# One block for the first experts and the second attention of a two-layer transformer kernel

**Profile.** The page is one execution under the profiler, slowest core; times in us unless marked ns, Lnnn a source line. Parts: engine busy times, 40 slices in busy tenths (PEclk is TensorE's granted clock), DMA queues, the critical chain, the costliest instruction groups (busy, mean ns, idle before and its releaser), DMA issues. The chain is left out here.

```text
span 1468.9 us, 23084 instructions
## 1 busy us (share of the span) xinstructions
PE 1385.1 (94%) x7248; PEld 914.2 (62%) x7248; DVE 777.2 (53%) x2162; ACT 657.4 (45%) x1443; POOL 549.8 (37%) x719
## 2 busy tenths in 40 slices
PE   7779999989995999998899999999999999999997
PEld 4456666757663777776444444444544677667886
DVE  7557777756821333332577677677656386521111
ACT  3446666653331232332466666666666203332221
POOL 0177878750771000003355645634434101223111
PEclk9989999999996999999999999999999999999999
DMA  7786464503664898987723211210010342112450
GB/s 254 229 235 198 149 203 157 180 16 116 236 235 162 281 285 280 285 282 254 248 62 104 65 56 67 79 58 29 30 58 1 58 173 72 40 38 84 148 166 25
DMA packets 176501, 209.31 MB, mean 142 GB/s; under 512 B 25285, under 2 KB 149993, under 8 KB 176400
## 3 DMA queue, kind: packets, MB, share of 16 engines
q1 hardware_dynamic: 141328, 153.93, 33.2%
q10 hardware_dynamic: 26624, 33.56, 6.3%
q0 software_dynamic: 8448, 20.55, 4.2%
HBM read 125.57 MB, written 84.97 MB: 143 GB/s over the span
## 5 line engine op out<-in xcount | busy, mean ns | idle before, releaser
L1219 POOL TENSOR_SCALAR a_prob<-a_prob,a_recip 128x512 f32<-128x512 f32 x256 | 174.9, 695 | 210.5 <-DVE a_recip L1352 210.0
L1420 ACT ACTIVATE a_prob<-a_ps_s,a_nmax 128x512 f32<-128x512 f32 x256 | 174.2, 686 | 89.5 <-DVE a_nmax L1347 79.5
L565 ACT ACTIVATE a_pT<-a_ps_t 128x512 f32<-128x512 f32 x256 | 150.3, 601 | 101.3 <-PE a_ps_t L505 91.9
L485 POOL TENSOR_SCALAR a_low<-a_low,a_nmax 128x512 f32<-128x512 f32 x256 | 174.1, 697 | 56.4 <-DVE a_nmax L542 56.2
L1347 DVE TENSOR_REDUCE a_nmax<-a_ps_s 128x1 f32<-128x512 f32 x256 | 163.8, 682 | 49.3 <-PE a_ps_s L1265 49.0
L1274 PEld LDWEIGHTS a_ps_t<-c_ident,a_prob 128*128 128x128 f32 x1024 | 109.9, 141 | 103.9 <-issue 62.4
L505 PE MATMUL a_ps_t<-c_ident,a_low 128*128 128x128 f32 x1024 | 155.3, 274 | 1.6 <-POOL a_low L485 1.6
L505 PEld LDWEIGHTS a_ps_t<-c_ident,a_low 128*128 128x128 f32 x1024 | 129.1, 142 | 25.7 <-POOL a_low L485 4.1
L1274 PE MATMUL a_ps_t<-c_ident,a_prob 128*128 128x128 f32 x1024 | 140.8, 280 | 3.8 <-POOL a_prob L1219 3.4
L1056 DVE COPY e_xT<-e_ps_x 128x512 f32<-128x512 f32 x64 | 44.3, 692 | 185.2 <-PE e_ps_x L972 185.2
L983 PE MATMUL e_ps_h<-e_xT,e_w 128*128 128x256 f32 x512 | 130.9, 400 | 3.1 <-DMA e_w<-in_L_ffn_w 1.1
(11 more groups left out here) (282 smaller groups left out, 2142.0 us busy)
## 6 DMA issues: line engine op xcount, KB each, us to landing
scratch_xe<-a_blank SPq DMA_DIRECT2D x36, 512.0 KB, 4.7
e_rows<-scratch_xe SPq DMA_DIRECT2D x64, 256.0 KB, 4.0
e_w<-in_L_ffn_w SPq DMA_DIRECT2D x64, 256.0 KB, 2.9
scratch_y<-e_y ACTq DMA_DIRECT2D x64, 256.0 KB, 3.9
e_w<-in_L_ffn_w SPq DMA_DIRECT2D x64, 128.0 KB, 3.3
a_kT<-scratch_kT SPq DMA_DIRECT2D x16, 512.0 KB, 3.6
a_v<-scratch_v SPq DMA_DIRECT2D x16, 512.0 KB, 4.5
a_qs<-scratch_qp SPq DMA_DIRECT2D x96, 64.0 KB, 3.1
```

The lines of the kernel that those rows point to most:

```text
L485: nc.gpsimd.tensor_scalar(low[u % LOW][:, :], low[u % LOW][:, :], -1.0, nmax[:, u:u + 1], ALU.mult, ALU.add).then_inc(s["shifted"], 1)
L565: nc.scalar.activation(pT[n % 2][h][:, :, t * P:(t + 1) * P], ps_t[w % TB][:, :].rearrange("p (k s) -> p k s", k=NT), ACT.Exp).then_inc(s[ ...
L1219: nc.gpsimd.tensor_scalar(prob[w % PROBS][:, h, :], prob[w % PROBS][:, h, :], recip[:, 2 * w + h:2 * w + h + 1], 1.0, ALU.mult, ALU.mult). ...
L1420: nc.scalar.activation(prob[u % PROBS][:, h, :], ps_s[u % 2][h][:, :], ACT.Exp, bias=nmax[:, 2 * u + h:2 * u + h + 1], accum_out=total[:, ...
```

**Timings so far.**

| | before |
|---|---|
| median of 3 runs | 1471.08 us (1468.82 to 1471.26) |
| the profiled execution's own time | 1470.88 us |
| span of the profile | 1468.9 us |
| PE busy | 1385.1 us (94%) |
| DVE, ACT, POOL busy | 777.2, 657.4, 549.8 us |
| the experts' last TensorE work ends | about 674.1 us from the span's start |
| the attention's first TensorE work | 678.65 us |
| DMA queues' share between 679 and 709 us | 0.73 in the first 6 us, then 1.02 to 1.07 |

**Reference program.**

```python
x = x + _L0_xattn_ref(_layernorm(x), ctx_1024, ctx_1024, ...)    # 16 heads of 16
x = x + _L0_ffn_ref(_layernorm(x), router_w, w1, w2)             # 64 experts, top 4
x = x + _L1_xattn_ref(_layernorm(x), ctx_1024, ctx_1024, ...)    # 16 heads of 64
# then the second feed-forward, 8 experts and a dense branch

# _L0_ffn_ref
h1 = jnp.einsum('ech,ehf->ecf', buf, w1)
g = jax.nn.silu(h1[..., :I]) * h1[..., I:]
y = jnp.einsum('eci,eih->ech', g, w2)
perm_y = y[expert_id, pos]
out = jnp.zeros((T, h)).at[token_idx].add(perm_y * perm_probs[:, None])

# _L1_xattn_ref
q, k, v = query @ w_q, key @ w_k, value @ w_v
attn = jax.nn.softmax(q @ k.T * scale, axis=-1)
out = (attn @ v) @ w_o
```

**Modification.** The two stage functions now return what they would put into a block, and one block takes both, without a barrier between them. ScalarE no longer waits for the last four stores; GpSimd does, in front of its first gather. The exit with the clearing of semaphores stands behind the routing stage, in front of the experts. Some buffers are allocated in another order, so that what is written early in the attention doesn't lie on what the last experts still read. Indentation is left out of this diff, and so is what only moves with it.

```diff
 def experts0_stage(nc, c, io, d):
...
-        with nc.Block() as block:
+    def programs(block):
             @block.sync
             def _(sp):
...
                 leave(BODIES - 1, DEEP - 1)
-                for i in range(DEEP):
-                    act.wait_ge(s_saved[i], 16 * BODIES + 16)
...
                 gate(BODIES - 1, DEEP - 1)
 
+    return programs, [(s_saved[i], 16 * BODIES + 16) for i in range(DEEP)]
 
-def attention_stage(nc, c, io, d):
+def attention_stage(nc, c, io, d, combined):
...
+        pT = [st.sb("pT0", [P, 2, NT, S])]
+        prob = [st.sb(f"prob{i}", [P, 2, S]) for i in range(PROBS)]
+        pT.append(st.sb("pT1", [P, 2, NT, S]))
         wq = st.sb("wq", [P, KD, HEADS * DH1])
         qT, kT = [st.sb(f"qT{i}", [P, 2, S]) for i in range(2)], [st.sb(f"kT{i}", [P, 2, S]) for i in range(2)]
         v = [st.sb(f"v{i}", [P, NT, W]) for i in range(3)]
-        prob = [st.sb(f"prob{i}", [P, 2, S]) for i in range(PROBS)]
         nmax, total, recip = (st.sb(n, [P, 2 * STEPS]) for n in ("nmax", "total", "recip"))
-        pT = [st.sb(f"pT{i}", [P, 2, NT, S]) for i in range(2)]
...
-        ps_s = [[st.ps(f"s{i}{h}") for h in range(2)] for i in range(2)]
         ps_t = [st.ps(f"t{h}") for h in range(2)]
+        late_s = [st.ps(f"s1{h}") for h in range(2)]
         ps_o, ps_p = st.ps("o"), st.ps("p")
+        ps_s = [[st.ps(f"s0{h}") for h in range(2)], late_s]
...
-        with nc.Block() as block:
+    def programs(block):
...
             @block.gpsimd
             def _(pool):
+                for signal, count in combined:
+                    pool.wait_ge(signal, count)
                 for r in range(R):
                     nc.gpsimd.indirect_dma_start(out=rows[:, r, :], ...
...
         with nc.cleanup_on_exit():
-            for stage in (project_stage, masked_attention_stage, route0_stage, experts0_stage):
+            for stage in (project_stage, masked_attention_stage, route0_stage):
                 stage(nc, c, io, d)
         with ExitStack() as late:
             st = Store(nc, late, "late")
+            c["w1"], c["w2"] = st.sb("w1", [P, KD, I1]), st.sb("w2", [P, KI, D])
+            c["wg"], c["b1"] = st.sb("wg", [P, KD, E1 + 2]), st.sb("b1", [P, KI])
+            experts, combined = experts0_stage(nc, c, io, d)
             c["o1"] = [...
-            c["w1"], c["w2"] = st.sb("w1", [P, KD, I1]), st.sb("w2", [P, KI, D])
-            c["wg"], c["b1"] = st.sb("wg", [P, KD, E1 + 2]), st.sb("b1", [P, KI])
-            attention_stage(nc, c, io, d)
+            attention = attention_stage(nc, c, io, d, combined)
+            with nc.Block() as block:
+                experts(block)
+                attention(block)
             tail_stage(nc, c, io, d, out)
```

More of the change, by code:

```diff
@@ L1080, in attention_stage, with _, turn, first @@
-def attention_stage(nc, c, io, d):
+    def programs(block):
+        @block.sync
+        def _(sp):
+            with sp.Fori(0, BODIES) as body:
+                for i in range(DEEP):
+                    e = body * DEEP + i
+                    sp.wait_ge(s["turned"], e + 1)
+                    sp.dma_start(rows[i][:, :, :], at(x_in, e)).then_inc(s_rows[i], 16)
+                    sp.wait_ge(s["y"], e + 1)
+                    sp.dma_start(w1[i][:, :, :], at(io["L0_ffn_w1"], e).rearrange("(k p) f -> p k f", p=P)).then_inc(s_w[i], 16)
+                    sp.dma_start(w2[i][:, :], at(io["L0_ffn_w2"], e)).then_inc(s_w[i], 16)
+        @block.tensor
+        def _(pe):
+            pe.sem_inc(s["turned"], DEEP)
+            pe.sem_inc(s["y"], DEEP)
+            def turn(body, i):
+                e = body * DEEP + i
+                pe.wait_ge(s_rows[i], body * 16 + 16)
+                pe.wait_ge(s["xT_out"], e + 1)
+                for k in range(KD):
+                    for h in range(HALVES):
+                        last = nc.tensor.transpose(ps_x[i % 2][:, k * CAP0 + h * P:k * CAP0 + (h + 1) * P],
+                                                   rows[i][:, h, k * P:(k + 1) * P], c["ident"][:, :])
+                last.then_inc(s["turned"], 1)
+            def first(body, i):
+                e = body * DEEP + i
+                pe.wait_ge(s_w[i], body * 32 + 32)
+                pe.wait_ge(s["xT_out"], e + 1 + 2)
+                pe.wait_ge(s["gated"], e + 1)
+                for m in range(2):
+                    for k in range(KD):
+                        last = nc.tensor.matmul(ps_h[i % 2][:, m * CAP0:(m + 1) * CAP0], w1[i][:, k, m * I0:(m + 1) * I0],
+                                                xT[i % 2][:, k, :], start=k == 0, stop=k == KD - 1)
+                last.then_inc(s["h"], 1)
+            def second(body, i):
+                e = body * DEEP + i
+                pe.wait_ge(s["gated"], e + 1 + 2)
+                pe.wait_ge(s["y_out"], e + 1)
+                for h in range(HALVES):
+                    last = nc.tensor.matmul(ps_y[i % 2][:, h * D:(h + 1) * D], g[i % 2][:, h * P:(h + 1) * P], w2[i][:, :],
+                                            start=True, stop=True)
+                last.then_inc(s["y"], 1)
+            turn(0, 0)
+            for i in range(DEEP):
+                first(0, i)
+                turn((0, 1)[i == DEEP - 1], (i + 1) % DEEP)
+                if i >= 1:
+                    second(0, i - 1)
+            with pe.Fori(1, BODIES - 1) as body:
+                for i in range(DEEP):
+                    first(body, i)
+                    turn(body + 1 if i == DEEP - 1 else body, (i + 1) % DEEP)
+                    second(body - 1 if i == 0 else body, (i - 1) % DEEP)
+            for i in range(DEEP):
+                first(BODIES - 1, i)
+                if i < DEEP - 1:
+                    turn(BODIES - 1, i + 1)
+                second(BODIES - 2 if i == 0 else BODIES - 1, (i - 1) % DEEP)
+            second(BODIES - 1, DEEP - 1)
+        @block.scalar
+        def _(act):
+            act.sem_inc(s["y_out"], 2)
+            for i in range(DEEP):
+                act.sem_inc(s_saved[i], 16)
+            def silu(body, i):
+                act.wait_ge(s["h"], body * DEEP + i + 1)
+                act.wait_ge(s["gated"], body * DEEP + i + 1)
+                nc.scalar.activation(sg[i % 2][:, :], ps_h[i % 2][:, 0:CAP0], ACT.Silu).then_inc(s["silu"], 1)
+            def leave(body, i):
+                e = body * DEEP + i
+                act.wait_ge(s["y"], e + 1 + DEEP)
+                act.wait_ge(s_saved[i], body * 16 + 16)
+                nc.scalar.copy(y[i][:, :, :], ps_y[i % 2][:, :].rearrange("p (h f) -> p h f", h=HALVES)).then_inc(s["y_out"], 1)
+                act.wait_ge(s["y_out"], e + 1 + 2)
+                act.dma_start(at(y_out, e), y[i][:, :, :]).then_inc(s_saved[i], 16)
+            for i in range(DEEP):
+                silu(0, i)
+                if i >= 1:
+                    leave(0, i - 1)
+            with act.Fori(1, BODIES) as body:
+                for i in range(DEEP):
+                    silu(body, i)
+                    leave(body - 1 if i == 0 else body, (i - 1) % DEEP)
+            leave(BODIES - 1, DEEP - 1)
+        @block.vector
+        def _(dve):
+            dve.sem_inc(s["xT_out"], 2)
+            dve.sem_inc(s["gated"], 2)
+            def xT_copy(body, i):
+                e = body * DEEP + i
+                dve.wait_ge(s["turned"], e + 1 + DEEP)
+                if not (isinstance(body, int) and e < 2):
+                    dve.wait_ge(s["h"], e - 1)
+                nc.vector.tensor_copy(xT[i % 2][:, :, :], ps_x[i % 2][:, :].rearrange("p (k s) -> p k s", k=KD)).then_inc(s["xT_out"], 1)
+            def gate(body, i):
+                e = body * DEEP + i
+                dve.wait_ge(s["silu"], e + 1)
+                dve.wait_ge(s["y"], e + 1 + DEEP - 2)
+                nc.vector.tensor_tensor(g[i % 2][:, :], sg[i % 2][:, :], ps_h[i % 2][:, CAP0:2 * CAP0], ALU.mult).then_inc(s["gated"], 1)
+            xT_copy(0, 0)
+            for i in range(1, DEEP):
+                xT_copy(0, i)
+                gate(0, i - 1)
+            with dve.Fori(1, BODIES - 1) as body:
+                for i in range(DEEP):
+                    xT_copy(body, i)
+                    gate(body - 1 if i == 0 else body, (i - 1) % DEEP)
+            for i in range(DEEP):
+                xT_copy(BODIES - 1, i)
+                gate(BODIES - 2 if i == 0 else BODIES - 1, (i - 1) % DEEP)
+            gate(BODIES - 1, DEEP - 1)
@@ new lines, in programs, with _, load_kv, load_weights @@
+    def programs(block):
+        @block.sync
+        def _(sp):
+            def load_kv(n):
+                if n == KV_EARLY // 4:
+                    kv.wait_saved(sp)
+                if n >= 2:
+                    sp.wait_ge(s["scores"], 2 * PER_ITEM * (n - 1))
+                if n >= 3:
+                    sp.wait_ge(s["pv"], 2 * (n - 2))
+                sp.dma_start(kT[n % 2][:, :, :], d["kT1"][n]).then_inc(s_kv[n % 2], 16)
```

(274 more changed lines are left out.)

385 lines of the change are left out of this document (removed).

**Outcome.** The kernel needs nearly the same time, 0.38% more.

| | before | after |
|---|---|---|
| median, 9 runs each | 1469.07 us (1465.96 to 1471.39) | 1475.00 us (1469.96 to 1479.76) |
| ratio, 95% interval | | 1.0038 (1.0023 to 1.0053) |
| span of the profile | 1468.9 us | 1471.0 us |
| busy PE | 1385.1 us | 1380.5 us |

The change makes the kernel slower, by 0.38%, some 5.6 us. These nine runs of the kernel before include the three shown above.

What follows compares the result with a forecast made beforehand. The chain of last expert store, gathers, last adds, norm and first transposes was taken to bind; 0.3 + 2 - 1, so 1 to 2 us less of 1471.08, gave about 1469.5 us, range 1466 to 1473 us.

Steps and rivals of the forecast that it cites:

- Which chain binds: Boundary from experts to second attention: last store, gathers, last adds, norm and first transposes bind; key and value products end before needed.
- What the earlier start is worth: TensorE's products at the boundary: start about 4.5 us sooner, which alone buys nothing and lengthens the 2.07 us wait.
- When the last store lands: Last expert store beside SyncE's earlier loads: landing at 3.9 to 4.5 us, first gather near 679, gain 0 to 0.5 us.
- The prediction's upper bound for this: Between the last store's landing and first gather: without block exit and semaphore clearing, up to 1.8 us can fall away.
- What the loads give back at the gathers: Last gathers, behind a shorter load backlog: landing of 6.2 us falls to 4 to 5 us, a gain of 1 to 2 us.
- The cleanup: Semaphore clearing and its barrier, moved in front of the experts where nothing hides them: a cost of about 1 us.
- The case on the other side: Boundary: store held back 4 us or more, gathers still 6.2 us, TensorE at half clock: 1474 us; slower by over 0.2%: 0.13.

**Why the prediction was wrong.**

The forecast was 1469.5 us in a range of 1466 to 1473, a small gain or none. Measured were 1475.00 against 1469.07 us, 0.38% slower. The main cause is double. SyncE, freed of the barrier, issues its large loads 14 us earlier, and they hold back the last expert store, on which the gathers wait: from its issue to the first gather 7.59 us pass instead of 4.44. And TensorE, done sooner with its products and served later, stands still for 10.90 us instead of 2.07 and then works at a mean granted clock of 0.58: from the first transposes of the attention to its first scores 9.91 us pass instead of 6.31. The whole stretch from store to scores grew from 44.99 to 50.98 us: 3.15 us by the late gathers and 3.60 by the clock, less 0.76 between gathers and transposes. With SyncE made to wait for the stores, the first cause alone was gone, and the kernel took 1.0019 (1.0003 to 1.0035) of the time before; with TensorE also kept busy by seven needless matmuls, both were gone, and it took 0.9985 (0.9974 to 0.9996).

Point by point:

- **Which chain binds.** The prediction held that the stores, gathers, adds and the norm bind and not the products, so that an earlier start of TensorE lengthens its wait. That was right.
- **What the earlier start is worth.** It was said that this alone buys nothing. This step failed: the sum has no term for what a longer wait does to the clock. The half clock behind it cost 3.60 us, and the prediction named it only in the case that it gave 0.13. With SyncE's loads put behind the stores and TensorE still early, the wait was 7.67 us and the stretch behind the transposes 9.73 us; with the wait also filled down to 1.38 us by needless matmuls the stretch was 6.31 us, the value of before. The clock is at one of two levels, 1.2 or 2.4 GHz, and the rows show the lower one: 3.78 us for matmuls of 1.98 us. The Trainium skill (TensorE: Matmul & The Clock Gate, Part 1) says that the gate follows how busy the array has lately been; the trace agrees, 0.18 us of work in the 11 us before.
- **When the last store lands.** The early loads were seen, but priced at a landing of 3.9 to 4.5 us and a first gather near 679 us, a gain of 0.3 us in the sum. This term was mis-sized most: the gather started at 682.60 us, 7.59 us behind the issue, a loss of 3.15 us. The median of 3.9 us was that of stores beside the experts' loads of 128 and 256 KB; here the last stores ran beside some 4 MB of loads issued in the 10 us before, at a DMA share of 1.05 instead of 0.30, and the last two took 6.7 us to land. With the loads held behind the stores the gather started 3.01 us behind the issue: leaving out the block's exit and the clearing is worth 1.43 us of the 4.44. The prediction's upper bound for this was 1.8 us, though its own rows (679.35 less 677.8) give 1.55. The Trainium skill (DMA: Bandwidth & Descriptors, section Queues, rings and completion order) states that each DMA engine takes the queues with work in turn, packet by packet; the trace agrees, in that both queues moved data between 674 and 678 us, 1.12 and 0.45 MB.
- **What the loads give back at the gathers.** From the first gather to the transposes 1 to 2 us were forecast as gain, and the sum took the full 2; it was 0.76 us (34.24 to 33.48), and the gathers' median landing went only from 6.2 to 5.9 us, not to 4 or 5. The loads left little room, and the products' own results, issued sooner as well, took more than that: between 678 and 707 us SyncE's queue moved 4.49 MB instead of 5.13, and ScalarE's 4.56 instead of 2.99. That this is why the gathers gained so little wasn't tried by itself.
- **The cleanup.** About 1 us in front of the experts was forecast, 0.87 us measured (9.39 instead of 8.52 us from the last scatter to the first load). With the cleanup moved alone, the time was 1.0011 (0.9996 to 1.0025) of before; it is not the main cause, as the kernel that took 0.9985 has it moved as well.
- **The case on the other side.** Stores held back by 4 us or more (by 4.6, 7.59 us against 3.01), gathers that land no faster, and half clock behind a longer wait are what happened, except for the 0.76 us above. But its 1474 us was not worked out: it is 2.9 us over the 1471.08 us that the forecast started from, the half clock alone cost 3.60, and the figure lay outside the stated range. That it comes within 1 us of the measured 1475.00 is luck. The case got 0.13; the two halves were taken for unlikely extras, while both follow from what the diff removes, the barrier that had held back SyncE and TensorE together.

Three things stay open. How often an execution of the kernel before also meets half clock there is not known: with the cleanup alone moved one did so behind a wait of 2.11 us, and the profiled one of before did not behind 2.07 us. The price of the clock with the early loads in place was seen in a stretch (6.26 us with the array kept busy too long), not in a time; ten added matmuls left 2.81 us of wait, the clock still fell, and the kernel stayed at 1.0039. And the kernel with both causes undone is some 2 us faster than its three stretches at the boundary account for.

**What to carry to other kernels.**

A barrier between two stages may be doing work: before it goes, list what each engine will issue sooner, and ask above all which large loads will then run beside the stores that the next chain waits for. Give such loads a wait of their own, on the stores' semaphores. An engine that starts early on work with slack wins nothing and may come to its next critical piece idle; for TensorE that cost twice here, since behind waits of 7.67 and 10.90 us it worked at half clock.

**What the runs showed of the hardware that was not expected.**

The loads got far more than half of the DMA engines. DMA queues between 674 and 678 us in the kernel after; q1 holds SyncE's loads, q10 ScalarE's stores; packets, MB, share of 16 engines:

```profile
q1 hardware_dynamic: 574, 1.12, 72.7%
q10 hardware_dynamic: 468, 0.45, 31.9%
```

In about the same stretch of before, 674 to 678.5 us, only the stores' queue worked:

```profile
q10 hardware_dynamic: 544, 0.52, 33.9%
...
scratch_y<-e_y ACTq DMA_DIRECT2D x2, 256.0 KB, 2.2
```

The two last stores, 2.2 us to landing in the median before, took 6.7 us after, and 2.1 us with the loads held behind them. The queues sent packets in like numbers, 574 and 468, but the loads' were larger, 1.95 KB against 0.96 KB in the mean (MB by packets). So here the queue with the smaller packets got the smaller part; that the packet size is the reason was not tried by itself.

The granted clock could fall behind waits as short as 2.11 and 2.81 us in two runs, and stay up behind 2.07 and 1.38 us in two others. A wait of this length can't be told to be harmless from one profile.
